# Attention's last steps: who copies the values out, and in which order TensorE turns them

## The chip, the cores and the metric

The kernel runs on all 8 cores of one Trainium2 chip. Each core computes 128 of the 1024 rows of the output (half of one of four batch entries) and exchanges nothing with the others. The metric is the device time of one execution in microseconds, that of the slowest core; times are medians over runs.

## The reference

Four residual steps on `x` (4 x 256 x 256): a selective state-space block over the context, a mixture of experts, a cross attention, and a second mixture of experts. Only the third step and the beginning of the fourth matter here.

```python
x = x + tanh(g_xattn[1]) * xattn(layernorm(x), ctx, pos, pos, Wq, Wkv, Wout, bout)
# xattn: 32 heads of 8 columns, 256 context rows
logits = einsum('bqhd,bkhd->bhqk', q, k) / sqrt(8)
w = softmax(logits, axis=-1)
attn = einsum('bhqk,bkhd->bqhd', w, v).reshape(b, n, 256)
out = attn @ Wout + bout
x = x + tanh(g_ffn[1]) * ffn(layernorm(x), ...)     # router, 8 experts, top 2
```

## The kernel before

All work of one core lies in one program with a list of instructions for each engine, written out by hand; engines meet at semaphores. An engine takes its instructions in the order written, so the order of the text is the order of the work.

In the attention, the 32 heads are worked on as 16 pairs (`PAIRS`) for scores and exponentials and as 8 sets of four heads (`SETS`) for the values. TensorE computes the scores less their maximum of pair m (`scores_less_max`, line 1334), turned so that context rows lie on partitions; ScalarE takes the exponential out of PSUM into `p_exp` (line 731); TensorE multiplies it with the values (`values(g)`, line 1344). The values are kept with a block of ones beside them (`v_ones`), so that a head's output has 8 columns of attention and, beside them, the sum of its exponentials. One head writes a block of 32 output partitions, half of it zeros; four heads fill the 128 partitions. The heads of the next set add their part into the other half of the same blocks, so two sets make one region of 128 x 128, and there are four regions r = 0 to 3: regions 0 and 1 lie side by side in one PSUM bank, regions 2 and 3 in a bank each. Values 7 are issued in two halves, each of which waits for the exponential of its own pair.

A region still has heads on partitions. It is copied to SBUF as `o_rows[:, r, :]` (before: three ScalarE copies by `region_rows`, line 713: one for regions 0 and 1 together behind the exponential of pair 13, one each for regions 2 and 3 behind the last exponential), and TensorE turns it with `rows_turned(r)` (line 1371), so that the 128 query rows lie on partitions. Two regions make one half of the heads. VectorE divides each half by its sums: a reciprocal (line 1029) and a multiplication (line 1031) write `attn`. TensorE turns that half back with `attn_turn` (line 1379), ScalarE copies it to `attn_t` (line 719), and TensorE multiplies it with the output weights twice: turned, for the experts that follow (`out_product_turned`, line 1393), and straight, for the residual and its norm (`out_product`, line 1399).

Beside this, VectorE makes the residual with the bias less its mean, `x_at_b` (lines 1015 to 1021), TensorE turns it (`rows_b_turned`, line 1386), and VectorE copies it to `x_bt` (line 1025). Line 1035 adds it to the second product when that is ready, and gives the experts their input `xnt`.

The order at the end of TensorE's attention before is: values 6, rows 0 and 1, values 7, the residual's turn, row 2, the turn of attention's first half, row 3, the second product, and so on. On VectorE the residual's copy (line 1025) stands ahead of the second half's reciprocal; ahead of all this are three copies of maxima (line 994) on which the scores of the last pairs wait.

Of the kernel before, what the change touches and what calls it, by code (L numbers as in the profile page):

```python
# [20 lines left out]
ACT = mybir.ActivationFunctionType  # L21
# [6 lines left out]
T = P  # L28
D = 256
HALVES = D // P  # L30
# [14 lines left out]
PAIRS = NH // 2  # L45
SETS = NH // 4
# [49 lines left out]
def program(nc, first, dt_w, x_batch, mixer_w, x_own, consts, consts_bf, kv, wq, wout, bout, gu0, down0, gu1, down1,  # L96
            out):
    ctx = ExitStack()
    with ctx:
# [59 lines left out]
        def soft(i, own):  # L159
# [69 lines left out]
        o_rows = room[:, 7424:7936].rearrange("p (r l) -> p r l", r=4)  # L229
# [10 lines left out]
        x_bt = y_gated[:, :].rearrange("p (e l) -> p e l", e=HALVES)  # L240
# [26 lines left out]
                for k, more in (("m0", ("xnt_ready",)), ("at", ("xnt_ready",)), ("m1", ()))}  # L267
# [5 lines left out]
            sem(n) for n in ("ang_ready", "cos_ready", "k_ready", "k_copied", "v_ready", "v_copied", "ones_ready",  # L273
                             "k_zero", "k_parts_ready", "scratch_stored", "k_stacked", "warm_zero"))
        (q_ready, q_zero, q_second_copied, q_parts_ready, q_parts_by_pool, q_turned, q_copied, s1_ready, max_done, m_zero, m_parts_ready, m_parts_last, m_turned_ready,
         m_copied, m_by_dve, k_sel, s2_ready, exp_done, pv_done, o_copied, o_turned, attn_ready, attn_turned, attn_copied, o_ready,
         stored) = (
            sem(n) for n in ("q_ready", "q_zero", "q_second_copied", "q_parts_ready", "q_parts_by_pool", "q_turned", "q_copied", "s1_ready", "max_done",
                             "m_zero", "m_parts_ready", "m_parts_last", "m_turned_ready", "m_copied", "m_by_dve", "k_sel", "s2_ready", "exp_done", "pv_done",
                             "o_copied", "o_turned", "attn_ready", "attn_turned", "attn_copied", "o_ready", "stored"))  # L280
        x_done, x_at_ready, bias_ready, q_mean_ready, wq_centred, wout_centred, x_b_ready, x_b_turned, zt_ready = (
            sem(n) for n in ("x_done", "x_at_ready", "bias_ready", "q_mean_ready", "wq_centred", "wout_centred", "x_b_ready", "x_b_turned", "zt_ready"))
        block = ctx.enter_context(nc.Block())
# [9 lines left out]
        S1_BANKS, S2_BANKS, MT_BANK, O_BANKS = bank[0:3], (bank[4], bank[5], bank[6]), bank[7], (bank[3], bank[3], bank[7], bank[1])  # L293
        MT_BANKS_DVE, OT_BANKS, AT_BANKS, Z_BANK, ZT_BANKS, XB_BANK = (bank[7], bank[1], bank[2]), (bank[5], bank[6]), (bank[0], bank[4]), bank[0], (bank[5], bank[7]), bank[2]
# [30 lines left out]
        ROWS_BY_ACT = MAX_GROUPS - len(MT_BANKS_DVE)  # L325
        EXP_RING = 8
        QUERIES_AT = {0: 3, 2: 4, 3: 5, 4: 6, 6: 7}
        HALF_TURN = PAIRS - 3

        def group_heads(j):  # L330

# [186 lines left out]
        def _(act):  # L518
            ch = Chain(act, act_step)
# [184 lines left out]
            def maxima_rows(j):  # L704

                act.wait_ge(m_turned_ready, j + 1)
                ch.then(act.activation(q_stack[STACK:, group_heads(j), :],  # L707
                                       MT_BANK[STACK:, 0:T].unsqueeze(1).broadcast_to([BLOCK, 2 * GROUP_PAIRS, T]),
                                       ACT.Copy), m_copied)

            def region_rows(start, end):
                act.wait_ge(pv_done, 2 * end)
                ch.then(act.activation(o_rows[:, start:end, :],
                                       O_BANKS[start][:, 0:(end - start) * T].rearrange("p (r l) -> p r l", l=T),
                                       ACT.Copy), o_copied)

            def attn_turn(half):
                act.wait_ge(attn_turned, half + 1)
                ch.then(act.activation(attn_t[:, half, :], AT_BANKS[half][:, 0:T], ACT.Copy), attn_copied)
# [5 lines left out]
            for m in range(PAIRS):  # L725
                if m % GROUP_PAIRS == 0 and m // GROUP_PAIRS + 1 < ROWS_BY_ACT:
                    maxima_rows(m // GROUP_PAIRS + 1)
                act.wait_ge(s2_ready, m + 1)
                if m >= EXP_RING:
                    act.wait_ge(pv_done, (m - EXP_RING) // 2 + 1)  # L730
                ch.then(act.activation(p_exp[:, m % EXP_RING, :, :, :],  # L731
                                       S2_BANKS[m % 3][:, :].rearrange("p (h k l) -> p h k l", h=2, k=2), ACT.Exp,
                                       scale=SCALE), exp_done)
                if m == HALF_TURN:
                    region_rows(0, 2)
            for region in (2, 3):
                region_rows(region, region + 1)
            attn_turn(0)
            attn_turn(1)
            norm_rstd("m1")  # L740
# [3 lines left out]
        def _(dve):  # L744
            ch = Chain(dve, dve_step)
# [245 lines left out]
            def maxima_rows(j):  # L991

                dve.wait_ge(m_turned_ready, j + 1)
                ch.then(dve.tensor_copy(q_stack[STACK:, group_heads(j), :],  # L994
                                        MT_BANKS_DVE[j - ROWS_BY_ACT][STACK:, 0:T].unsqueeze(1).broadcast_to(
                                            [BLOCK, 2 * GROUP_PAIRS, T])), m_by_dve)
# [14 lines left out]
            for j in range(ROWS_BY_ACT + 1, MAX_GROUPS):  # L1011
                maxima_rows(j)

            dve.wait_ge(bias_ready, 1)
            ch.then(dve.tensor_tensor(x_at_b[:, :], xs["at"][:, :], gated_b[:, :], ALU.add))
            ch.behind()
# [2 lines left out]
            ch.then(dve.bn_aggr(mv_b[:, :], stats_b[:, :]))  # L1019
            ch.behind()  # L1020
            ch.then(dve.tensor_scalar(x_at_b[:, :], x_at_b[:, :], mv_b[:, 0:1], None, ALU.subtract), x_b_ready)
            for half in range(2):
                if half:
                    dve.wait_ge(x_b_turned, 1)
                    ch.then(dve.tensor_copy(x_bt[:, :, :], XB_BANK[:, 0:HALVES * T].rearrange("p (e l) -> p e l", e=HALVES)))
                dve.wait_ge(o_turned, half + 1)
                heads = slice(half * NH // 2, (half + 1) * NH // 2)
                o_half = OT_BANKS[half][:, 0:2 * T].rearrange("p (h c) -> p h c", h=NH // 2)
                ch.then(dve.reciprocal(recip[:, heads], o_half[:, :, HD]))
                ch.behind()  # L1030
                ch.then(dve.tensor_tensor(attn[:, heads, :], o_half[:, :, 0:HD],
                                          recip[:, heads].unsqueeze(2).broadcast_to([P, NH // 2, HD]), ALU.mult), attn_ready)
            for e in range(HALVES):
                dve.wait_ge(zt_ready, e + 1)
                ch.then(dve.scalar_tensor_tensor(xnt[:, e, :], ZT_BANKS[e][:, 0:T], gate[:, 1:2], x_bt[:, e, :], ALU.mult, ALU.add),
                        norm["m1"]["xnt_copied"])
# [11 lines left out]
        def _(pe):  # L1048
# [29 lines left out]
            for e in range(HALVES):  # L1078
                pe.matmul(bank[e][:, 0:L + TAPS - 1], w_in[:, e * P:(e + 1) * P], ctx_s[:, :],
                          start=True, stop=True).then_inc(xin_ready, 1)  # L1080
# [11 lines left out]
            for k in range(HALVES):  # L1092
                pe.wait_ge(u_ready, k + 1)
                for e in range(HALVES):
                    last = pe.matmul(DT_BANK[:, e * L:(e + 1) * L], w_dtx[:, k, e * P:(e + 1) * P], u[:, k, :],
                                     start=False, stop=(k == 1), skip_group_check=True)
# [183 lines left out]
            for half, to in enumerate(Q_BANKS):  # L1280
                for e in range(HALVES):
                    pe.wait_ge(norm["at"]["xnt_copied"], e + 1)
                    last = pe.matmul(to[:, 0:D // 2], xnt[:, e, :], w_q[:, e, half * D // 2:(half + 1) * D // 2],
                                     start=(e == 0), stop=(e == 1))
# [55 lines left out]
            def head_values(g, s, kt):  # L1340

                region = g // 2
                at = T if region == 1 else 0
                return pe.matmul(O_BANKS[region][s * BLOCK:(s + 1) * BLOCK, at:at + T],  # L1344
                                 v_ones[:, kt, 4 * g + s, :], p_exp[:, (2 * g + s // 2) % EXP_RING, s % 2, kt, :],
                                 start=(g in FIRST_IN_BANK and kt == 0), stop=(g % 2 == 1 and kt == 1),
                                 skip_group_check=True)

            def values(g):

                if g == 0:
                    pe.wait_ge(q_copied, 8)
                if g == SETS - 1:
                    for turn in range(2):
                        pe.wait_ge(exp_done, 2 * g + 1 + turn)
                        for kt in range(2):
                            for s in range(2):
                                last = head_values(g, 2 * turn + s, kt)
                else:
                    pe.wait_ge(exp_done, 2 * g + 2)  # L1360
                    for kt in range(2):
                        for s in range(4):
                            last = head_values(g, s, kt)
                last.then_inc(pv_done, 1)

            def rows_turned(r):

                half = r // 2
                pe.wait_ge(o_copied, max(r, 1))
                pe.wait_ge(exp_done, PAIRS - 2 + half)  # L1370
                last = pe.transpose(OT_BANKS[half][:, r % 2 * T:(r % 2 + 1) * T], o_rows[:, r, :], ident_f[:, :])
                if r % 2:
                    last.then_inc(o_turned, 1)
# [9 lines left out]
            def rows_b_turned():  # L1383
                pe.wait_ge(x_b_ready, 1)
                for e in range(HALVES):
                    last = pe.transpose(XB_BANK[:, e * T:(e + 1) * T], x_at_b[:, e * P:(e + 1) * P], ident_f[:, :])
                last.then_inc(x_b_turned, 1)
# [28 lines left out]
                if step >= LAG_VALUES and (step - LAG_VALUES) % 2 == 1:  # L1416
                    values((step - LAG_VALUES) // 2)
            values(SETS - 2)
            for r in range(2):
                rows_turned(r)  # L1420
            values(SETS - 1)
            rows_b_turned()
            rows_turned(2)
            attn_turn(0)
            rows_turned(3)
            out_product_turned(0)
            attn_turn(1)
            out_product(0)
# [105 lines left out]
```

## Time and profile before

| | us |
|---|---|
| median of 3 runs | 109.50 (109.47 to 109.65) |
| the profiled execution | 109.23 |
| its span on the slowest core, first to last instruction | 107.5 |
| TensorE's matmuls busy | 101.2 (94%) |
| ScalarE busy | 71.4 (66%) |
| VectorE busy | 69.4 (65%) |
| GpSimd busy | 46.5 (43%) |

The spans of the eight cores lie between 106.6 and 107.5 us. Times in rows are microseconds from the start of the span of the slowest core, core 4. Matmuls are pipelined: one that starts 0.11 us behind another can itself be 0.27 us long, so a merged row of several matmuls says how long it was from the first start to the last end. Busy shares are means over the whole span; for this change only the stretch from 82 to 89 us counts.

### The profile page before, as it was taken

How to read it: one execution, taken by the hardware profiler on the slowest of the kernel's cores; microseconds unless marked ns; L12 is line 12 of the kernel's file. 1: busy time of each engine (PE TensorE's matmuls, PEld its weight loads, DVE VectorE, ACT ScalarE, POOL GpSimd, SP SyncE). 2: the span in 40 equal slices, each digit the busy share in tenths (PEclk: the TensorE clock that was granted, in tenths of full speed). 3: DMA queues.
4: the chain of work that ended last, by engine and by line, in shares of the span. 5: the costliest groups of instructions: out<-in, count | busy, mean ns of one | idle time of the engine just before them, and what ended most of it. 6: DMA issues, size and time to landing. Idle time of an engine off the chain costs nothing.

```text
span 107.5 us, 2245 instructions; the slowest of 8 cores (106.6 to 107.5 us)
## 1 busy us (share of the span) xinstructions
PE 101.2 (94%) x802; PEld 68.6 (64%) x802; DVE 69.4 (65%) x174; ACT 71.4 (66%) x156; POOL 46.5 (43%) x87
## 2 busy tenths in 40 slices
PE   6999999999999999999999998898999999999990
PEld 2477433667889755676779753456766666468870
DVE  0099899969989618995851057599879348743201
ACT  4468979799995078795959631899998724433310
POOL 6388759998999940892000006466420000000000
PEclk9999999999999999999999999999999999999999
DMA  2897999999999999823245300000000000000001
GB/s 42 203 261 189 311 293 301 340 315 308 293 315 325 343 325 316 311 79 95 82 134 153 128 0 0 0 6 0 0 6 0 6 0 0 3 0 0 0 3 49
DMA packets 5691, 14.86 MB, mean 138 GB/s; under 512 B 736, under 2 KB 2528, under 8 KB 5608
## 3 DMA queue, kind: packets, MB, share of 16 engines
q1 hardware_dynamic: 5680, 14.72, 44.9%
q8 instruction: 6, 0.10, 0.4%
q14 instruction: 5, 0.04, 0.1%
HBM read 14.20 MB, written 0.52 MB: 137 GB/s over the span
## 4 chain that ended last, share of the span: by engine, by line
PE 64%; DVE 15%; ACT 15%; issue 3%; POOL 0%; DVEq 0%; POOLq 0%
PE bank L1238 17%; PE bank L1260 11%; ACT bank L599 5%; PE bank L1052 5%; PE bank L1199 4%; PE bank L1344 3%; PE bank L1118 3%; PE bank L1249 3%; PE bank L1305 3%; DVE early L765 2%; PE bank L1334 2%; ACT room L701 2%; PE bank L1295 2%; ACT room L707 2%; DVE room L994 1%
## 5 line engine op out<-in xcount | busy, mean ns | idle before, releaser
L1238 PE MATMUL bank<-w_gu,xnt 128*128 128x384 f32 (+4 forms) x80 | 25.2, 461 | 0.1
L1238 PEld LDWEIGHTS bank<-w_gu,xnt 128*128 128x128 f32 x80 | 14.7, 189 | 8.1 <-issue 0.8
L1052 PE MATMUL bank<-warm 128*128 128x512 bf16 x48 | 14.2, 417 | 0.9 <-DVE mean_of L754 0.9
L960 DVE SCALAR_TENSOR_TENSOR experts_room<-experts_room,weight,bank 128x176 f32<-128x176 f32 (+9 forms) x25 | 7.7, 356 | 10.4 <-ACT experts_room L658 10.3
L1260 PE MATMUL bank<-w_down,experts_room 128*128 128x256 f32 (+1 forms) x56 | 13.6, 381 | 0.0
L658 ACT ACTIVATE experts_room<-bank,rstd_m 128x384 f32<-128x384 f32 (+2 forms) x10 | 5.5, 552 | 9.2 <-PE bank L1238 9.2
L989 DVE TENSOR_REDUCE mx<-bank 128x2 f32<-128x512 f32 x16 | 9.9, 683 | 2.6 <-PE bank L1305 2.6
L1260 PEld LDWEIGHTS bank<-w_down,experts_room 128*128 128x128 f32 (+1 forms) x56 | 9.9, 190 | 1.3 <-issue 0.3
L599 ACT ACTIVATE bank<-delta,a_neg 128x127 f32<-128x127 f32 x32 | 9.7, 365 | 0.0
L828 DVE TENSOR_TENSOR_SCAN room<-bank,room 128x512 f32<-128x512 f32 x8 | 9.4, 1214 | 0.4 <-ACT bank L599 0.4
L731 ACT ACTIVATE room<-bank 128x512 f32<-128x512 f32 x16 | 8.8, 598 | 0.6 <-PE bank L1334 0.3
L478 POOL TENSOR_TENSOR room<-room,experts_room 128x512 f32<-128x512 f32 x7 | 8.7, 1275 | 0.5 <-DVE room L828 0.3
L1199 PE MATMUL bank<-ident_f,room 128*128 128x128 f32 x60 | 8.4, 285 | 0.4 <-POOL room L478 0.3
L1199 PEld LDWEIGHTS bank<-ident_f,room 128*128 128x128 f32 x60 | 7.5, 191 | 1.3 <-POOL room L478 1.0
L683 ACT ACTIVATE k_stack<-consts_b 32x1024 bf16<-32x1024 bf16 x8 | 8.0, 1043 | 0.1
L1052 PEld LDWEIGHTS bank<-warm 128*128 128x128 bf16 x48 | 4.8, 107 | 5.1 <-issue 1.7
L468 POOL TENSOR_TENSOR room<-du,experts_room 128x512 f32<-128x512 f32 x6 | 7.5, 1271 | 0.2 <-ACT experts_room L604 0.2
L345 POOL TENSOR_TENSOR room<-room,cos_t 128x128 f32<-128x128 f32 x1 | 0.4, 398 | 16.0 <-ACT room L696 16.0
L701 ACT ACTIVATE room<-bank 96x512 bf16<-96x512 f32 x8 | 4.5, 592 | 2.8 <-PE bank L1295 2.6
L1305 PE MATMUL bank<-k_stack,room 96*128 96x256 bf16 x32 | 5.9, 274 | 0.3 <-ACT room L701 0.3
L1334 PE MATMUL bank<-room,k_stack 128*128 128x128 bf16 x64 | 6.0, 220 | 0.2
L673 ACT ACTIVATE experts_room<-bank 128x384 f32<-128x384 f32 (+2 forms) x10 | 4.5, 452 | 2.0 <-PE bank L1249 2.0
(227 smaller groups left out, 187.4 us busy)
## 6 DMA issues: line engine op xcount, KB each, us to landing
w_gu<-in_gu SPq DMA_DIRECT2D x6, 768.0 KB, 15.2
w_down<-in_down SPq DMA_DIRECT2D x8, 384.0 KB, 14.7
k_stack<-scratch SPq DMA_DIRECT2D x9, 128.0 KB
w_gu<-in_gu SPq DMA_DIRECT2D x1, 777.0 KB, 9.0
w_gu<-in_gu SPq DMA_DIRECT2D x1, 776.0 KB, 16.5
w_down<-in_down SPq DMA_DIRECT2D x2, 256.0 KB, 19.7
w_gu<-in_gu SPq DMA_DIRECT2D x1, 512.0 KB, 16.1
kvs<-in_kv SPq DMA_DIRECT2D x1, 384.0 KB, 5.5
```

What stands on the lines that cost most here:

```text
L478: ch.then(pool.tensor_tensor(hc[:, g % 4, :, :, :], states[:, g % 4, :, :, :], of.unsqueeze(2).broadcast_to([P, 2, HALVES, T]), ALU.mult), ...
L599: ins = act.activation(to[:, j, e, 1:T], delta[:, e, 1:T], ACT.Exp, scale=a_neg[:, e, n:n + 1])
L683: ch.then(act.activation(k_stack[STACK:, heads, :], sel_head[:, heads].unsqueeze(2).broadcast_to([BLOCK, 4, L]), ACT.Copy), k_sel)
L731: ch.then(act.activation(p_exp[:, m % EXP_RING, :, :, :], S2_BANKS[m % 3][:, :].rearrange("p (h k l) -> p h k l", h=2, k=2), ACT.Exp, scal ...
L828: ch.then(dve.tensor_tensor_scan(states[:, g % 4, :, :, :].rearrange("p j e l -> p (j e l)"), DA_BANKS[g % RING][:, :], dbu[:, 2 * g:2 * g ...
L989: ch.then(dve.tensor_reduce(mx[:, 2 * m:2 * m + 2], S1_BANKS[m % 3][:, :].rearrange("p (h k) -> p h k", h=2), AX.X, ALU.max), max_done)
L1052: pe.matmul(spare[:, 0:FILL], warm.broadcast_to([P, P]), warm.broadcast_to([P, FILL]), start=True, stop=True)
L1199: last = pe.matmul(Y_SSM[:, e * P:(e + 1) * P], hc[:, g % 4, j, e, :], ident_f[:, :], start=False, stop=(g == GROUPS - 1), skip_group_chec ...
L1238: last = pe.matmul(banks[c % 2][:, 0:cols.stop - cols.start], xnt[:, e, :], w[:, e, cols], start=(e == 0), stop=(e == 1))
L1260: last = pe.matmul(Y_MOE[:, 0:D], ht[0:rows, c % 2, i, :], w_down[k][0:rows, c * KT + i, :], start=(c == 0 and i == 0), stop=(c == n - 1 a ...
L1305: last = pe.matmul(S1_BANKS[m % 3][:, s * L:(s + 1) * L], q_stack[0:STACK, h, :], k_stack[0:STACK, h, :], start=True, stop=True)
L1334: last = pe.matmul(S2_BANKS[m % 3][:, (2 * s + kt) * T:(2 * s + kt + 1) * T], k_stack[:, h, kt * P:(kt + 1) * P], q_stack[:, h, :], start= ...
```

## The change

ScalarE's copy of regions 0 and 1 behind the exponential of pair 13 and its copy of region 2 are taken out. VectorE makes them: regions 0 and 1 ahead of the residual's steps, region 2 behind them. ScalarE keeps the copy of region 3, under a semaphore of its own. TensorE runs values 7 directly behind values 6, then turns rows 0, 1 and 2, then the residual, then row 3, and then attention's first half. VectorE's copy of the turned residual moves behind both halves' multiplications.

```diff
 # ScalarE
-            def region_rows(start, end):
-                act.wait_ge(pv_done, 2 * end)
-                ch.then(act.activation(o_rows[:, start:end, :],
-                                       O_BANKS[start][:, 0:(end - start) * T].rearrange("p (r l) -> p r l", l=T),
-                                       ACT.Copy), o_copied)
+            def last_region():
+                act.wait_ge(pv_done, SETS)
+                ch.then(act.activation(o_rows[:, 3, :], O_BANKS[3][:, 0:T], ACT.Copy), o_last_copied)
...
-                if m == HALF_TURN:
-                    region_rows(0, 2)
-            for region in (2, 3):
-                region_rows(region, region + 1)
+            last_region()
 # VectorE
+            def region_rows(start, end):
+                dve.wait_ge(pv_done, 2 * end)
+                ch.then(dve.tensor_copy(o_rows[:, start:end, :],
+                                        O_BANKS[start][:, 0:(end - start) * T].rearrange("p (r l) -> p r l", l=T)), o_copied)
+
+            region_rows(0, 2)
             dve.wait_ge(bias_ready, 1)
...
+            region_rows(2, 3)
             for half in range(2):
-                if half:
-                    dve.wait_ge(x_b_turned, 1)
-                    ch.then(dve.tensor_copy(x_bt[:, :, :], XB_BANK[:, 0:HALVES * T].rearrange("p (e l) -> p e l", e=HALVES)))
                 dve.wait_ge(o_turned, half + 1)
...
+            dve.wait_ge(x_b_turned, 1)
+            ch.then(dve.tensor_copy(x_bt[:, :, :], XB_BANK[:, 0:HALVES * T].rearrange("p (e l) -> p e l", e=HALVES)))
+            ch.behind()
 # TensorE, rows_turned(r)
-                pe.wait_ge(o_copied, max(r, 1))
+                if r == 3:
+                    pe.wait_ge(o_last_copied, 1)
+                else:
+                    pe.wait_ge(o_copied, max(r, 1))
 # TensorE, the order
             values(SETS - 2)
-            for r in range(2):
+            values(SETS - 1)
+            for r in range(3):
                 rows_turned(r)
-            values(SETS - 1)
             rows_b_turned()
-            rows_turned(2)
+            rows_turned(3)
             attn_turn(0)
-            rows_turned(3)
             out_product_turned(0)
```

## Rows read from the trace of the kernel before

**Rows 1.** The page: its first line and the engines' busy time, share and instructions.

```profile
span 107.5 us, 2245 instructions; the slowest of 8 cores (106.6 to 107.5 us)
PE 101.2 (94%) x802; PEld 68.6 (64%) x802; DVE 69.4 (65%) x174; ACT 71.4 (66%) x156; POOL 46.5 (43%) x87
```

**Rows 2.** The chain of waits: start us, us on the chain, engine and line.

```profile
80.88 0.71 DVE room L994
81.59 0.05 issue
81.63 0.40 PE bank L1334 x4
...
86.22 0.29 ACT late L719
```

**Rows 3.** Timeline of TensorE: start us, us, line, operation, [idle before it <- releaser].

```profile
83.67 0.40 PE L1334 MATMUL bank<-room,k_stack 128*128 128x128 bf16 x4
83.99 0.65 PE L1344 MATMUL bank<-room,v_ones 128*32 128x128 f32 x16
84.57 0.44 PE L1371 MATMUL bank<-ident_f,room 128*128 128x128 f32 x2
84.93 0.66 PE L1344 MATMUL bank<-room,v_ones 128*32 128x128 f32 x16
85.52 0.44 PE L1386 MATMUL bank<-ident_f,late 128*128 128x128 f32 x2
85.80 0.27 PE L1371 MATMUL bank<-ident_f,room 128*128 128x128 f32 x1
85.91 0.27 PE L1379 MATMUL bank<-ident_f,late 128*128 128x128 f32 x1
...
86.55 0.71 PE L1393 MATMUL bank<-late,w_out 128*128 128x128 f32 x4 [0.21 <-ACT late L719]
87.09 0.27 PE L1379 MATMUL bank<-ident_f,late 128*128 128x128 f32 x1
```

**Rows 4.** Line 1344's instructions (ns min/median/max); timeline of TensorE at the second turned row.

```profile
L1344 PE MATMUL bank<-room,v_ones x128: 272/273/297, 75.9 to 85.3; 128*32 128x128 f32 x128
...
84.73 0.27 PE L1371 MATMUL bank<-ident_f,room 128*128 128x128 f32 x1
```

**Rows 5.** Timeline of ScalarE from exponential 13 to the last region's copy.

```profile
82.97 0.60 ACT L731 ACTIVATE room<-bank 128x512 f32<-128x512 f32 x1 [0.31 <-PE bank L1334]
83.47 0.38 ACT L713 ACTIVATE room<-bank 128x256 f32<-128x256 f32 x1
83.73 1.09 ACT L731 ACTIVATE room<-bank 128x512 f32<-128x512 f32 x2
84.68 0.31 ACT L713 ACTIVATE room<-bank 128x128 f32<-128x128 f32 x1
85.68 0.28 ACT L713 ACTIVATE room<-bank 128x128 f32<-128x128 f32 x1 [0.69 <-PE bank L1344]
```

**Rows 6.** Timeline of VectorE from the residual to line 1035.

```profile
80.88 1.35 DVE L994 CAST room<-bank 32x512 bf16<-32x512 f32 x2
...
83.40 0.35 DVE L1021 TENSOR_SCALAR late<-late,mv_b 128x256 f32<-128x256 f32 x1
85.04 0.26 DVE L1029 RECIPROCAL recip<-bank 128x16 f32<-128x16 f32 x1 [1.29 <-PE bank L1371]
85.33 0.29 DVE L1031 TENSOR_TENSOR late<-bank,recip 128x128 f32<-128x128 f32 x1
86.00 0.42 DVE L1025 COPY y_gated<-bank 128x256 f32<-128x256 f32 x1 [0.37 <-PE bank L1386]
...
88.26 0.61 DVE L1035 SCALAR_TENSOR_TENSOR xnt<-bank,gate,y_gated 128x128 f32<-128x128 f32 x2 [1.30 <-PE bank L1393]
```

**Rows 7.** Groups by line and shape, VectorE: busy us, mean ns, idle before.

```profile
L858 DVE COPY s_t<-bank 128x128 f32<-128x128 f32 x1 | 0.3, 291 | 0.6 <-PE bank L1133 0.6
```

**Rows 8.** Line 1070's instructions: ns min/median/max, first and last start.

```profile
L1070 PE MATMUL bank<-ident_f,late x2: 328/328/328, 62.6 to 62.9; 128*128 128x128 f32 x2
```

More of the change, by code:

```diff
@@ L275, in program @@
         (q_ready, q_zero, q_second_copied, q_parts_ready, q_parts_by_pool, q_turned, q_copied, s1_ready, max_done, m_zero, m_parts_ready, m_parts_last, m_turned_ready,
-         m_copied, m_by_dve, k_sel, s2_ready, exp_done, pv_done, o_copied, o_turned, attn_ready, attn_turned, attn_copied, o_ready,
+         m_copied, m_by_dve, k_sel, s2_ready, exp_done, pv_done, o_copied, o_last_copied, o_turned, attn_ready, attn_turned, attn_copied, o_ready,
          stored) = (
@@ L279, in program @@
                              "m_zero", "m_parts_ready", "m_parts_last", "m_turned_ready", "m_copied", "m_by_dve", "k_sel", "s2_ready", "exp_done", "pv_done",
-                             "o_copied", "o_turned", "attn_ready", "attn_turned", "attn_copied", "o_ready", "stored"))
+                             "o_copied", "o_last_copied", "o_turned", "attn_ready", "attn_turned", "attn_copied", "o_ready", "stored"))
         x_done, x_at_ready, bias_ready, q_mean_ready, wq_centred, wout_centred, x_b_ready, x_b_turned, zt_ready = (
@@ L327, in program @@
         QUERIES_AT = {0: 3, 2: 4, 3: 5, 4: 6, 6: 7}
-        HALF_TURN = PAIRS - 3
         def group_heads(j):
```

## The prediction

> **What bounds the kernel now.** I read the page first: the slowest core's span is 107.5 us and TensorE is busy for 94% of it [rows 1]. That share is an average over many stages, so I went on to the chain of waits for the stretch of the change, then to the timelines of TensorE, ScalarE and VectorE from 82 to 89 us, and last to single rows for durations.
>
> The chain shows who ends last in each step [rows 2]. Until 81.6 us it is VectorE: its last maxima copies (line 994) release the scores of pair 12 at 81.63. From there to 86.2 us it is TensorE alone, one group after another, until ScalarE's copy of the first turned attention half (line 719, 86.22) takes over. The timeline of TensorE shows the same without a gap [rows 3]: scores of pair 15 (83.67), values 6 (83.99), the first two turned rows (84.57, line 1371), values 7 (84.93), the residual's turn (85.52, line 1386), row 2 (85.80), and the turn of attention's first half (85.91, line 1379). Behind it TensorE does wait: the second product (line 1393) starts at 86.55 for ScalarE.
>
> The question for any edit here is therefore when line 1379 can start. Two things can set it: TensorE's own list, or VectorE's reciprocal and multiplication (lines 1029 and 1031), which need rows 0 and 1 turned. In the kernel before, those two end at 85.33 + 0.29 = 85.62 [rows 6], and line 1379 starts at 85.91: VectorE's work is hidden with 0.29 to spare, because it runs beside values 7. This is what the change takes away.
>
> **The change part by part.** The steps of the clock below are those of the trace of before.
>
> *ScalarE loses the copy of regions 0 and 1.* It ran from 83.47 between the exponentials of pairs 13 and 14 [rows 5], so exponential 14 now starts at 83.47 instead of 83.73 and ends at 84.07 (one takes 0.60). Exponential 15 must wait for its scores: 83.67 + 0.40 = 84.07 [rows 3], plus 0.04 for the hand-over (line 1379's turn ends at 85.91 + 0.27 = 86.18 and ScalarE starts at 86.22 [rows 2, 3]), so it runs from 84.11 to 84.71, against 84.82 before. None of this stood in the chain, so by itself it gains nothing. ScalarE's copy of region 2 goes as well; its copy of region 3 stays.
>
> *VectorE gets two copies.* The first, 128x256 out of PSUM, is of the shape and kind of line 1025: 0.42. The second, 128x128, is like line 858: 0.29 [rows 6, 7]. The bounds are near: ScalarE's own copy of the larger one took 0.38 [rows 5]. VectorE is free from 82.23; its work of lines 1015 to 1021 ends at 83.40 + 0.35 = 83.75 and then idles until 85.04 [rows 6]. With the first copy ahead, that work ends near 84.2, and the second copy near 84.5; both waits (four and six sets of values done) are over by then, as values 5 stand ahead of the scores of 83.67 in TensorE's list. TensorE needs the first copy and the residual from 85.1 on only. So the copies cost nothing, with some 0.6 of cover; without the cover each would add its 0.29 to 0.42. Queued behind them are only these same steps.
>
> *TensorE turns rows 0, 1 and 2 behind values 7.* Values 7 now follow values 6 directly. One matmul of them is 0.27 long [rows 4], so the last of values 6 starts at 83.99 + 0.65 - 0.27 = 84.37, and the sixteen of a set are 0.025 apart: (0.65 - 0.27) / 15 [rows 3]. So values 7 begin at 84.40 and not 84.93. Their second half needs exponential 15, and that is done at 84.71: with 0.05 of hand-over it starts at 84.76, where TensorE could have begun at 84.60. Its last matmul starts at 84.76 + 7 x 0.025 = 84.94.
>
> Between values and turned rows the trace shows a pause each time: 84.37 to 84.57, then 84.73 to 84.93, then from values 7's last start (84.93 + 0.66 - 0.27 = 85.32) to 85.52: 0.20 every time [rows 3, 4]. The Trainium skill, page "TensorEngine Tiling (Array Packing)", section "Key Properties", says that a change of the tiling mode drains TensorE; the values write 32-column tiles and the turns the full array, and the trace agrees, with 0.20 for each change. By that rule alone the new order, which has one such change where the old had three, would be a gain. That is a rival below.
>
> One pause of 0.20 puts row 0 at 85.14. Rows 0 and 1 take 0.44 as a pair [rows 3], to 85.58. VectorE starts its reciprocal 0.03 behind, as before (84.57 + 0.44 = 85.01, then 85.04) [rows 6]: 85.61. The two operations take 85.62 - 85.04 = 0.58: the first half is ready at 86.19. The hand-over from VectorE to TensorE took 0.05 in the chain (81.59 to 81.63) [rows 2], so line 1379 starts at 86.24. The trace does not show it on a waiting TensorE; the nearest rows are its own 0.27 in a full pipe and 0.33 for line 1070, a like turn that had waited [rows 3, 8]. I take 0.33 for the waiting engine: 86.57. ScalarE's copy comes 0.04 later, at 86.61, where it stood at 86.22. **The sum is +0.39 us.** With 0.27 it would be +0.33.
>
> TensorE's own list would have allowed more: row 2, the residual's two turns and row 3 come 0.11 apart, and line 1379 could start at 85.14 + 0.16 + 5 x 0.11 = 85.85. It waits there until 86.24. ScalarE's copy of region 3 comes at about 85.30 to 85.58 (it started 0.09 behind the last values before: 84.93 + 0.66 = 85.59, then 85.68 [rows 3, 5]), and row 3's turn would be due at 85.74, so that this wait is hidden too, by 0.1; if it isn't, there are 0.4 more until line 1379 is late by it.
>
> *The residual's copy (line 1025) moves behind both multiplications.* It ran from 86.00 for 0.42 between the two halves [rows 6]. In the new order the second pair of operations follows the first at once and ends near 86.19 + 0.58 = 86.77, the copy near 87.2. The second turn (line 1379 at 87.09 before, now 87.48) has 0.7 of room, but gains nothing, as it stands behind the second product's first four matmuls, which start 0.33 behind ScalarE's copy either way (86.22, 86.55). Line 1035, the copy's user, was at 88.26 and would be at 88.65: 1.4 of cover.
>
> From ScalarE's copy at 86.61 on, the order is unchanged, so the 0.39 stays until the end. No DMA is added or moved, and nothing on the queues of SP or GpSimd.
>
> The profiled execution took 109.23 us, of which 107.5 is the span; the median of the runs shown is 109.50. 109.23 + 0.39 = 109.62 for an execution like the profiled one, and 109.89 beside the median. **I forecast 109.9 us**, slower by 0.36%.
>
> **The rivals.** *A: the gain in TensorE's list is kept.* Two pauses fewer let line 1379 start at 85.85, or at 84.40 + 15 x 0.025 + 0.20 + 0.71 = 85.69 if exponential 15 isn't waited for, against 85.91: 0.06 to 0.22 less, 109.28 to 109.44. For it speaks that the chain has only TensorE in this stretch. It decides if VectorE's two operations are done by 85.8; against it, they need 0.58 behind row 1, and only four turns of 0.11 lie beside them now.
>
> *B: exponential 15 costs nothing.* Then row 0 comes 0.16 to 0.17 earlier, at 84.97, and the loss is 0.22: 109.72. For it: the gap is made of hand-overs of some hundredths; against it, the scores of pair 15 end at 84.07 and an exponential takes 0.60 in each of its rows.
>
> *C: a second wait joins.* ScalarE's copy of region 3, now ahead of line 1379 in TensorE's queue, or VectorE's copies come later than I have them, and hold rows and product up by another 0.2 to 0.4: 110.1 to 110.3. Against it is the cover named above.
>
> *D: the loss is hidden*, so that what line 1379 loses is taken up by shorter steps behind it: 109.5. The second half is ready earlier, but the trace shows no wait of TensorE for it.
>
> **How the numbers follow.** My forecast with its own range (109.75 to 110.0) gets 0.50, A 0.19, B 0.12, C 0.10, D 0.09. About 0.2%, here 0.22 us, is what a measurement of this kernel can tell from no change. B lies on that bound, half on either side; of A somewhat more than half, with the spread of a median, reaches faster. Faster: 0.11. Slower: 0.50 less 0.04 for the edge, 0.06 of B, 0.10 of C: 0.62. Within: the remaining 0.27. The range runs from A's lower end to halfway into C: 109.3 to 110.15.
>
> **What would show it.** In the trace of the changed kernel: values 7 directly behind values 6, their second half 0.1 to 0.2 late; one pause of 0.20 ahead of row 0; VectorE's reciprocal 0.47 behind row 0's start; a gap of about 0.4 on TensorE ahead of line 1379's turn, ended by VectorE; ScalarE's copy of the first half some 0.4 later than 86.22 on a like clock. The prediction is wrong if line 1379's turn follows row 3 without a gap, or if the chain in this stretch still has TensorE alone.

## The result, and the profile after

The changed kernel is slower: 110.18 us (median of 7 runs, 109.83 to 110.28) against 109.50 (109.13 to 109.69). The ratio is 1.0058, with a 95% interval from 1.0040 to 1.0076, that is 0.44 to 0.83 us more. The forecast was 109.9. The median lies above the forecast's own range (109.75 to 110.0) and 0.03 above the end of the whole range, 110.15; 109.50 x 1.0058 = 110.14 is just inside that one.

In most executions of the first four runs of the next section some cores were granted only 0.974 of TensorE's clock over the span and took some 2% longer, so the whole times of these runs (a ratio of 1.0108 for the rows ahead of values 6 among them) are not used, and only their steps are read.

The slowest core of the profiled execution is now core 1, with a span of 108.4 us. Cores reach the stretch at different times, so I read each stage from a common mark, the first scores of pair 13 (line 1334 before, 1335 after), and end it at the second product's first matmul (line 1393 before, 1397 after), which starts when ScalarE has copied attention's first half. The mark in the trace of before, on TensorE's timeline (start us, us, line, operation; a merged row runs from its first start to its last end):

```profile
82.54 0.62 PE L1334 MATMUL bank<-room,k_stack 128*128 128x128 bf16 x8
```

To 86.55 [rows 3] that is 4.01 us. The same timeline after:

```profile
82.93 0.62 PE L1335 MATMUL bank<-room,k_stack 128*128 128x128 bf16 x8
83.48 0.64 PE L1345 MATMUL bank<-room,v_ones 128*32 128x128 f32 x16
84.06 0.40 PE L1335 MATMUL bank<-room,k_stack 128*128 128x128 bf16 x4
84.39 1.39 PE L1345 MATMUL bank<-room,v_ones 128*32 128x128 f32 x32
85.70 0.55 PE L1375 MATMUL bank<-ident_f,room 128*128 128x128 f32 x3
86.09 0.38 PE L1390 MATMUL bank<-ident_f,late 128*128 128x128 f32 x2
86.31 0.27 PE L1375 MATMUL bank<-ident_f,room 128*128 128x128 f32 x1
86.82 0.33 PE L1383 MATMUL bank<-ident_f,late 128*128 128x128 f32 x1 [0.24 <-DVE late L1029]
87.51 0.71 PE L1397 MATMUL bank<-late,w_out 128*128 128x128 f32 x4 [0.37 <-ACT late L716]
```

From 82.93 to 87.51 it is 4.58 us: 0.57 more, which is most of the measured 0.68. The eight cores agree on both distances to 0.01. From the second product on, the steps keep their distances (its second part starts 1.19 behind the first, before 1.18), so the loss stands in these rows. Up to the scores of pair 15 (84.06; 1.13 behind the mark as before: 83.67 - 82.54) nothing has moved. Then two things differ from [rows 3]. Values 6 and 7 together take 1.31 from their first start to row 0 (84.39 to 85.70). And TensorE waits for VectorE ahead of line 1383's turn of attention's first half: row 3 starts at 86.31, the next turn only at 86.82.

The chain of waits shows the same change of hands; where TensorE's turns alone stood in it before, up to ScalarE's copy at 86.22 in [rows 2], VectorE's reciprocal and multiplication now lie between them:

```profile
85.77 0.38 PE bank L1375 x2
...
86.18 0.27 DVE recip L1027
...
86.47 0.30 DVE late L1029
...
86.82 0.34 PE bank L1383
...
87.18 0.29 ACT late L716
```

ScalarE's exponentials 13 to 15, the last of them once more by itself, and its one remaining copy, to be read beside [rows 5]:

```profile
83.36 1.72 ACT L728 ACTIVATE room<-bank 128x512 f32<-128x512 f32 x3 [0.31 <-PE bank L1335]
...
84.49 0.60 ACT L728 ACTIVATE room<-bank 128x512 f32<-128x512 f32 x1
...
85.82 0.28 ACT L712 ACTIVATE room<-bank 128x128 f32<-128x128 f32 x1 [0.73 <-PE bank L1345]
```

Exponential 15 ends at 84.49 + 0.60 = 85.09. What values 7 make of it shows in TensorE's timeline over two shorter stretches (each row begins with the first matmul still in flight there): the sixteen matmuls of values 7 begin with the first half at 84.84, and the second half begins at 85.14, 0.05 behind the exponential.

```profile
84.84 0.93 PE L1345 MATMUL bank<-room,v_ones 128*32 128x128 f32 x16
...
85.14 0.41 PE L1345 MATMUL bank<-room,v_ones 128*32 128x128 f32 x6
```

The last matmul of the set ends at 84.84 + 0.93 = 85.77 and so, being 0.27 long, starts at 85.50. The second half alone, eight matmuls, takes 0.36 from first start to last; before, all sixteen took 0.39 (84.93 to 85.32 [rows 3]).

VectorE's list after, beside [rows 6]: the two copies (line 1010), the first reciprocal, the residual's copy behind both multiplications, and the copy's user.

```profile
82.62 0.42 DVE L1010 COPY room<-bank 128x256 f32<-128x256 f32 x1
...
84.36 0.28 DVE L1010 COPY room<-bank 128x128 f32<-128x128 f32 x1
86.18 0.26 DVE L1027 RECIPROCAL recip<-bank 128x16 f32<-128x16 f32 x1 [1.53 <-PE bank L1375]
...
87.17 0.41 DVE L1032 COPY y_gated<-bank 128x256 f32<-128x256 f32 x1
89.29 0.61 DVE L1036 SCALAR_TENSOR_TENSOR xnt<-bank,gate,y_gated 128x128 f32<-128x128 f32 x2 [1.71 <-PE bank L1397]
```

The copies take 0.42 and 0.28 and VectorE idles for 1.53 behind them. They have cover to spare.

### The profile page after: what moved, and what is told of

Same layout as the page of the kernel before. It is cut to its first block, busy times and chain, and to the rows that moved or that the text cites. A ratio compares the mean times of both kernels' runs of the same rounds, so it can differ in the third digit from the quotient of the medians.

```text
span 108.4 us, 2246 instructions; the slowest of 8 cores (106.9 to 108.4 us)
## 1 busy us (share of the span) xinstructions
PE 102.0 (94%) x802; PEld 69.7 (64%) x802; DVE 69.9 (64%) x176; ACT 71.0 (65%) x154; POOL 46.5 (43%) x87
## 4 chain that ended last, share of the span: by engine, by line
PE 76%; ACT 11%; DVE 8%; issue 2%; POOL 0%; DVEq 0%; POOLq 0%
PE bank L1239 22%; PE bank L1261 11%; PE bank L1053 8%; ACT bank L598 5%; PE bank L1200 4%; PE bank L1345 3%; PE bank L1119 3%; PE bank L1250 3%; PE bank L1306 3%; PE bank L1080 2%; PE bank L1335 2%; ACT room L700 2%; PE bank L1296 2%; ACT room L706 2%; PE bank L1096 2%
```

## The experiments

The questions were: is it TensorE's order or VectorE's copies; how much is the exposed division and how much the split values 7; and can the pauses between 32-column values and full-width turns be saved without the loss. Of the first four runs only the steps are read; three of these kernels were run again for their time. Distances are from the first scores of pair 13 to the second product: 4.01 before, 4.58 after. Some expectations name a longer stretch, from the first scores of pair 15 to VectorE's last operation: 21.63 before, 22.21 after, so 0.58 more.

**The order alone, both ways.** First the changed kernel with TensorE's old order:

```diff
             values(SETS - 2)
-            values(SETS - 1)
-            for r in range(3):
+            for r in range(2):
                 rows_turned(r)
+            values(SETS - 1)
             rows_b_turned()
-            rows_turned(3)
+            rows_turned(2)
             attn_turn(0)
+            rows_turned(3)
```

> The changed kernel with TensorE's order of before: rows 0 and 1 between values 6 and 7, then the residual's turn, row 2, attention's first half, row 3. VectorE keeps the two copies and its late copy of the residual. Theory 1 (the loss comes from TensorE's order alone: VectorE's division behind row 1 is no longer hidden, and exponential 15 splits values 7 into two halves one behind the other): as before, 109.5 us within 0.15, row 0 at 0.58 behind the start of values 6, VectorE's first reciprocal hidden beside values 7. Theory 2 (the copies on VectorE cost, by delaying the residual or what follows): stays at 110.0 or above.

> The changed kernel with TensorE's order of before once more, for its time: its steps agreed with those of before to 0.01 us (21.63 from the first scores of pair 15 to the end in both), so that VectorE's copies cost nothing and the loss is in TensorE's order. Theory 1: within 0.15 of before. Theory 2 (something outside the stretch read): 0.4 or more slower.

Measured in the second run: 109.43 us against 109.49, ratio 0.9995 (0.9984 to 1.0006). Its TensorE timeline:

```profile
82.59 0.62 PE L1335 MATMUL bank<-room,k_stack 128*128 128x128 bf16 x8
...
84.62 0.44 PE L1375 MATMUL bank<-ident_f,room 128*128 128x128 f32 x2
...
86.60 0.71 PE L1397 MATMUL bank<-late,w_out 128*128 128x128 f32 x4 [0.21 <-ACT late L716]
```

82.59 to 86.60 is 4.01, as before. The three moves on ScalarE and VectorE show neither a cost nor a gain; theory 2 falls.

Then the kernel before with only the new order on TensorE (the same lines the other way round):

> The kernel before with only TensorE's order of the changed one; all copies stay on ScalarE and VectorE's list is the old one. Theory 1: slower than before by 0.6 to 0.75 us, 110.1 to 110.25, as exponential 15 ends some 0.1 later than in the changed kernel and the second half of values 7 with it; a gap on TensorE ahead of the turn of attention's first half, ended by VectorE. Theory 2: 109.5, as without the copies on VectorE nothing is lost.

> The kernel before with only TensorE's order of the changed one once more, for its time: its stretch was 22.34 us against 21.63. Theory 1: 0.6 to 0.8 slower than before. Theory 2: as before.

Measured in the second run: 110.02 us against 109.49, ratio 1.0043 (1.0026 to 1.0059), so 0.28 to 0.64 us more. Its TensorE timeline:

```profile
82.47 0.62 PE L1334 MATMUL bank<-room,k_stack 128*128 128x128 bf16 x8
...
86.48 0.33 PE L1379 MATMUL bank<-ident_f,late 128*128 128x128 f32 x1 [0.24 <-DVE late L1031]
87.17 0.71 PE L1393 MATMUL bank<-late,w_out 128*128 128x128 f32 x4 [0.37 <-ACT late L719]
```

82.47 to 87.17 is 4.70, 0.69 more than before and 0.12 more than in the changed kernel, where exponential 15 ends earlier as ScalarE no longer copies ahead of it: it ends 2.16 behind the mark there (85.09 less 82.93) and 2.29 here (at 84.14 + 0.62 = 84.76). In the steps this is what theory 1 said. The whole time's interval only just reaches the lower end of its 0.6 to 0.8.

**Values 7 without the wait for exponential 15.**

```diff
+                pair = 2 * g if g == SETS - 1 else 2 * g + s // 2
...
-                    p_exp[:, (2 * g + s // 2) % EXP_RING, s % 2, kt, :],
+                    p_exp[:, pair % EXP_RING, s % 2, kt, :],
...
-                        pe.wait_ge(exp_done, 2 * g + 1 + turn)
+                        pe.wait_ge(exp_done, 2 * g + 1)
```

> The changed kernel, but the second half of values 7 multiplies the exponentials of pair 14 once more and does not wait for pair 15 (part of the computation changed: pair 15's exponentials aren't used). All four column blocks of values 7 then run beside each other. Theory 1: the set takes 0.39 from first to last start instead of 0.76, row 0 comes 0.36 earlier, and the time falls by 0.36 to 109.8; the rest of the loss, 0.2 to 0.3, stays. Theory 3 (the loss is VectorE's division alone, and the wait for exponential 15 costs only its own 0.1): 110.1.

The whole time's interval (0.9944 to 1.0040) is too wide for the question. The steps are not; TensorE's timeline on core 0, at full clock:

```profile
82.64 0.62 PE L1335 MATMUL bank<-room,k_stack 128*128 128x128 bf16 x8
...
84.09 1.10 PE L1346 MATMUL bank<-room,v_ones 128*32 128x128 f32 x32
...
86.24 0.33 PE L1384 MATMUL bank<-ident_f,late 128*128 128x128 f32 x1 [0.24 <-DVE late L1029]
86.94 0.71 PE L1398 MATMUL bank<-late,w_out 128*128 128x128 f32 x4 [0.37 <-ACT late L716]
```

Values 6 and 7 take 1.10 instead of 1.39, and the distance is 4.30: 0.28 less than after. The second half of values 7 now starts 0.01 behind the first (84.57 and 84.56), in the changed kernel 0.30. I had expected 0.36, as I took the two halves for fully one behind the other; there they had overlapped by some hundredths. Theory 3, with only 0.1 for the wait, falls. The wait for VectorE stays, and with it 0.29 of the loss.

**The first half's turn without the wait for VectorE.**

```diff
-                pe.wait_ge(attn_ready, half + 1)
+                if half:
+                    pe.wait_ge(attn_ready, 2)
...
+                of = attn[:, NH // 2:, :].rearrange("p h d -> p (h d)") if half else x_at_b[:, 0:P]
...
```

The line that is left out turns `of` in place of the divided values, and the second product's first bank is another one, as the expectation says.

> The changed kernel, but TensorE's turn of attention's first half turns a half of the residual in place of the divided values and does not wait for VectorE (part of the computation changed: the first half's attention is not used; the second product's first bank is another one, so that it doesn't meet VectorE's reading). From the first scores of pair 15 to the last operation the kernel before takes 21.63 us, the changed one 22.21. Theory 1: the turn follows row 3 at the pace of the turns, 0.71 behind row 0, ScalarE's copy comes 0.45 earlier than in the changed kernel, and the stretch falls to 21.76; time 109.6 to 109.75. What stays, 0.13, is the split values 7 less the pause saved. Theory 4 (the division is hidden after all, something behind it limits): 22.1 or more.

Measured: 109.61 us against 109.42, ratio 1.0012 (1.0000 to 1.0024). Its TensorE timeline:

```profile
82.38 0.62 PE L1335 MATMUL bank<-room,k_stack 128*128 128x128 bf16 x8
...
85.86 0.27 PE L1385 MATMUL bank<-ident_f,late 128*128 128x128 f32 x1
86.50 0.71 PE L1397 MATMUL bank<-late,w_out 128*128 128x128 f32 x4 [0.37 <-ACT late L716]
```

4.12: 0.46 less than after, 0.11 more than before. The exposed division is worth that 0.46; theory 4 falls.

**Both waits taken out.** The two edits above in one kernel.

> The changed kernel with both waits taken out: the second half of values 7 uses pair 14's exponentials again, and the first half's turn takes the residual and does not wait for VectorE (both change part of the computation). Theory 1: the two losses add, row 0 at 1.36 behind the first scores of pair 15, the turn at 2.07 (before: 2.24), the stretch 21.46 against 21.63 before: 0.17 faster than before, which is what the two pauses saved are worth. If the two losses overlap, so that each alone hides the other: above 21.6.

Measured: 109.24 us against 109.42, ratio 0.9980 (0.9969 to 0.9990). Its TensorE timeline:

```profile
82.81 0.62 PE L1335 MATMUL bank<-room,k_stack 128*128 128x128 bf16 x8
...
86.01 0.27 PE L1386 MATMUL bank<-ident_f,late 128*128 128x128 f32 x1
86.65 0.71 PE L1398 MATMUL bank<-late,w_out 128*128 128x128 f32 x4 [0.37 <-ACT late L716]
```

3.84: 0.74 less than after, which is 0.28 and 0.46 added, and 0.17 less than before. So the loss has two parts that add, and under them lies the gain of rival A, which the change could not keep. It is less than two pauses of 0.20, for the most part because row 3's turn (0.11) now stands ahead of attention's, and values 7 start 0.09 behind the last of values 6.

**Rows 0 and 1 ahead of values 6.** If so, the gain should be had without leaving anything out, by turning rows 0 and 1 right behind the scores of pair 15 (both use the full array). Their division then lies beside values 6 and 7. Whether this order needs VectorE's early copy isn't shown: ScalarE's ended at 83.47 + 0.38 = 83.85 [rows 5], about when row 0 would start there.

```diff
+            for r in range(2):
+                rows_turned(r)
             values(SETS - 2)
             values(SETS - 1)
-            for r in range(3):
-                rows_turned(r)
             rows_b_turned()
-            rows_turned(3)
+            rows_turned(2)
             attn_turn(0)
+            rows_turned(3)
```

> The changed kernel with rows 0 and 1 turned ahead of values 6, behind the scores of pair 15; values 6 and 7 then follow one another, and the residual's turn, row 2, attention's first half and row 3 come in the order of before. The first half's division is hidden beside values 6 and 7, two of TensorE's pauses between 32-column values and full-width turns are gone, and values 7 come late enough for exponential 15. Theory 1: 0.1 to 0.25 faster than before, 109.25 to 109.4, the residual's turn some 0.2 earlier against the scores of pair 15. If the pauses aren't what they seem (only the time of the turns themselves counts): as before, 109.5.

> The kernel with rows 0 and 1 turned ahead of values 6 once more, with the others of this call on one chip: its stretch was 21.42 us on every core against 21.63 before, its whole time could not be told. Theory 1: 0.2 faster than before, 109.2 to 109.4.

Measured in the second run: 109.30 us against 109.42, ratio 0.9990 (0.9979 to 1.0001). Its TensorE timeline:

```profile
82.69 0.62 PE L1335 MATMUL bank<-room,k_stack 128*128 128x128 bf16 x8
...
83.81 0.40 PE L1335 MATMUL bank<-room,k_stack 128*128 128x128 bf16 x4
84.05 0.39 PE L1375 MATMUL bank<-ident_f,room 128*128 128x128 f32 x2
84.36 1.16 PE L1345 MATMUL bank<-room,v_ones 128*32 128x128 f32 x32
...
86.48 0.71 PE L1397 MATMUL bank<-late,w_out 128*128 128x128 f32 x4 [0.25 <-ACT late L716]
```

3.79, 0.22 less than before, as expected in the steps; the whole time doesn't tell it from no change. Between the scores, the last of which starts at 83.99 (0.22 long), and row 0 there is no pause: 0.06. Values 6 and 7 take 1.16, not 1.10, as exponential 15 still holds them a little: it ends at 84.25 + 0.60 = 84.85, and the second half of values 7 starts 0.05 behind it, at 84.90, which is 0.07 behind the first half. The next run put its scores ahead of values 5 as well:

```diff
-                if step >= LAG_VALUES and (step - LAG_VALUES) % 2 == 1:
+                if step >= LAG_VALUES and (step - LAG_VALUES) % 2 == 1 and step < PAIRS + LAG_EXP - 2:
                     values((step - LAG_VALUES) // 2)
+            values(SETS - 3)
             for r in range(2):
                 rows_turned(r)
```

> As the kernel with rows 0 and 1 ahead of values 6, and the scores of pair 15 also ahead of values 5. If the start of values 7's second half is set by exponential 15, and that by its scores, exponential 15 ends some 0.13 earlier, values 7 end some 0.1 earlier, and the stretch (from where the scores of pair 15 stood) falls by 0.1 more: 0.3 faster than before, 109.1 to 109.3. If something else limits values 7: as e6, 0.2 faster.

Measured: 109.20 us against 109.42, ratio 0.9976 (0.9964 to 0.9989). Its TensorE timeline:

```profile
82.76 0.84 PE L1335 MATMUL bank<-room,k_stack 128*128 128x128 bf16 x12
83.53 0.65 PE L1345 MATMUL bank<-room,v_ones 128*32 128x128 f32 x16
84.11 0.44 PE L1375 MATMUL bank<-ident_f,room 128*128 128x128 f32 x2
84.47 1.10 PE L1345 MATMUL bank<-room,v_ones 128*32 128x128 f32 x32
...
86.53 0.71 PE L1397 MATMUL bank<-late,w_out 128*128 128x128 f32 x4 [0.22 <-ACT late L716]
```

3.77, that is 0.02 less than the run ahead of it and not the 0.1 that an earlier exponential should have brought. Values 6 and 7 now take the 1.10 of a set without that wait, but rows 0 and 1 stand between values 5 and 6 and cost a pause on either side: from values 5's last start (83.53 + 0.65 - 0.27 = 83.91) to values 6 it is 0.56. TensorE's list held this kernel, not the exponential, which ended at 83.19 + 1.57 = 84.76, while the second half of values 7 started at 84.95, 0.01 behind the first.

That names the next step: rows 0 and 1 directly behind all the scores, and values 5, 6 and 7 in one piece. Rows 0 and 1 must then be turned into a bank that is free so early (of the line that gives out the banks only this name is shown). By these rows this order does need VectorE's copy: row 0 starts 0.68 behind the mark, where ScalarE's copy ended 1.31 behind it before (83.85 less 82.54).

```diff
-        OT_BANKS: (bank[5], bank[6])
+        OT_BANKS: (bank[0], bank[6])
...
-                pe.wait_ge(exp_done, PAIRS - 2 + half)
+                if half:
+                    pe.wait_ge(exp_done, PAIRS - 1)
+                else:
+                    pe.wait_ge(max_done, PAIRS)
...
-            values(SETS - 3)
             for r in range(2):
                 rows_turned(r)
+            values(SETS - 3)
             values(SETS - 2)
```

> As the last kernel, with rows 0 and 1 also ahead of values 5 (their half turned into another bank that is free by then), so that scores, rows 0 and 1, then values 5, 6 and 7 follow, with one change from full width to 32 columns where there were three. If TensorE's list with its pauses set the start of values 7 in the last kernel, values 7 end 0.1 to 0.15 earlier, limited now by exponential 15, and the time is 0.3 to 0.4 below that of before. If the pauses are not what held it: as the last one, 0.2 below.

Measured: 109.07 us against 109.49, ratio 0.9954 (0.9941 to 0.9967): 0.36 to 0.65 us less than before, and faster than both kernels. Its TensorE timeline:

```profile
82.73 0.84 PE L1335 MATMUL bank<-room,k_stack 128*128 128x128 bf16 x12
83.41 0.39 PE L1378 MATMUL bank<-ident_f,room 128*128 128x128 f32 x2
83.73 1.69 PE L1345 MATMUL bank<-room,v_ones 128*32 128x128 f32 x48
...
86.38 0.71 PE L1400 MATMUL bank<-late,w_out 128*128 128x128 f32 x4 [0.25 <-ACT late L716]
```

3.65, 0.36 less than before: 48 value matmuls in one piece, with one change of tiling ahead of them and one behind. Against the run ahead of it that is two changes fewer and 0.12 less, though exponential 15 holds values 7 again: it ends at 83.16 + 1.57 = 84.73, and their second half starts at 84.79, 0.16 behind the first (84.63). So some 0.15 are still to be had there, an estimate from the last section's table.

## Why the prediction was right, and where it fell short

The direction and the mechanism held: slower, because VectorE's division of the first half, hidden beside values 7 before, now stands between TensorE's turns. By its steps:

- *ScalarE.* Exponential 15 was to end at 84.71, that is 0.72 behind values 6's start (83.99); it ended 0.70 behind (85.09 against 84.39). Held.
- *VectorE's copies.* 0.42 and 0.29 forecast, 0.42 and 0.28 measured, without any effect on the time: with TensorE's old order the kernel is as fast as before. Held.
- *Values 7's second half.* Its start was to be 0.77 behind values 6's and was 0.75 (85.14). Its length was to be 7 x 0.025 = 0.18 and was 0.36. **This is the step that was mis-sized.** I took the pace of a set in which all four 32-column blocks of the array work beside each other, and used it for a half that has only two of them. With it I had the second half begin 0.20 behind the first where nothing holds it; it begins 0.01 behind, so the wait delayed it by 0.28, and not by the 0.16 of the prediction. The run that gives both halves the same pair took 0.29 less in values 6 and 7. (The first half began 0.45 behind values 6, where I had 0.41, which changed nothing.)
- *The pause ahead of row 0.* 0.20 forecast; 85.50 to 85.70 is 0.20. Held.
- *Division and turn.* From row 0's start to ScalarE's copy I had 86.61 - 85.14 = 1.47; it was 87.18 - 85.70 = 1.48, with the turn on the waiting engine at 0.33, as taken from line 1070 [rows 8]. Held. The run without this wait gave back 0.46.
- *The residual's copy.* No loss from it, as forecast. Its user (line 1036) started 0.59 behind the second product's second part, before 0.53 (87.73, then 88.26 in [rows 6]). The 0.06 goes with VectorE's list: 0.59 also with TensorE's old order (87.79, 88.38), 0.53 with the new order alone (88.36, 88.89). VectorE now has one wait more ahead of this line, for its own copy; that this is the cause was not tested. Line 1040 behind it starts 1.19 after that part, as line 1039 did before (88.70 to 89.89; 87.73 to 88.92), so it didn't show there.

The sum was therefore 0.39 where the steps show 0.57, and the difference of 0.18 is the length of the second half of values 7. The measured 0.68 is 0.57 within its interval (0.44 to 0.83); that the median came out beside C's 110.1 to 110.3 is no sign of C.

Of the rivals, A was the one to take seriously: its gain exists. The Trainium skill, page "TensorEngine Tiling (Array Packing)", section "Key Properties", names the drain at a change of tiling mode, and the runs agree: with both waits out the new order is 0.17 faster than the old in its steps, and with the values in one piece 0.36. No trace shows the drain itself; that the pause of 0.20 is absent between scores and turns (0.06), which both use the full array, fits it. Rival A failed here by the condition that it named, as VectorE's two operations were not done in time, and by the wait for exponential 15. B fell, and on the other side from where I looked: exponential 15 cost 0.28, not less than my 0.16. C fell: ScalarE's copy of region 3 ended at 86.10, ahead of row 3's turn at 86.31, and VectorE's copies held nothing up; the added loss came from values 7. D fell: behind the second product nothing was given back (0.58 are left at VectorE's last operation).

## What to carry to other kernels

Before work is moved behind something to save an engine a switch, ask which other engine worked in that shadow: here 0.58 us of VectorE had been hidden beside the last values, and came out. The same saving was to be had by moving that work ahead, to where its mode was in use already. And the pace of a group of instructions holds only for the whole group; a part of it that uses half of the array's blocks can take nearly as long as the whole.

## What the runs showed of the hardware

A set of sixteen value matmuls on four 32-column blocks takes 0.39 from its first start to its last, and eight on two blocks take 0.36. The two halves of a set run side by side, and what it costs to hold the second one back is as long as it is held, as five traces show (us):

| kernel | second half of values 7 behind the first | values 6 and 7, first start to last end |
|---|---|---|
| values 7 without the wait | 0.01 | 1.10 |
| scores and rows ahead | 0.01 | 1.10 |
| rows ahead of values 6 | 0.07 | 1.16 |
| the changed kernel | 0.30 | 1.39 |
| the order alone | 0.42 | 1.51 |

The second column less the first is 1.09 in every row. The changed kernel paid nearly a whole half, as its exponential 15 ended when the first half was nearly through. In the kernel with rows 0 and 1 ahead of values 6 the second half was held for 0.06, and that cost 0.06.

Between a 32-column value matmul and a full-width turn 0.20 pass from start to start, in either direction, and from scores to values some 0.15 (83.67 + 0.40 - 0.22 = 83.85 to 83.99 [rows 3]). From scores to a turn, both full-width, it is 0.06 (83.99 to 84.05 in the kernel with rows 0 and 1 ahead of values 6).
